# Graph attention in two layers: ScalarE compares the last two steps of two supertiles with one instruction

**Profile.** How to read it: one execution, slowest core, us unless ns; L and a number is a source line. 1 busy time by engine, 2 the same in 40 slices (tenths; PEclk the granted TensorE clock), 3 DMA queues, 4 the chain that set the end, 5 groups by cost and what they waited for, 6 DMA issues and landing times.

```text
span 421.2 us, 11741 instructions
## 1 busy us (share of the span) xinstructions
PE 396.4 (94%) x4386; PEld 385.2 (91%) x4386; DVE 358.5 (85%) x707; ACT 383.7 (91%) x609; POOL 267.7 (64%) x323
## 2 busy tenths in 40 slices
PE   4999999999999999999999999999999999999970
PEld 2998899999999999999998989999999999999960
DVE  3799889998888988888989988998989888888683
ACT  4998998989989899998999899999999999999930
POOL 4744296594977959597681218576768586776731
PEclk9999999999999999999999999999999999999995
DMA  7999949999999999999800000000000000000000
GB/s 136 103 105 105 86 33 96 104 72 91 76 103 101 73 104 70 102 81 93 70 15 0 14 15 2 2 26 2 27 2 26 2 25 0 25 0 26 2 26 16
DMA packets 39165, 21.67 MB, mean 51 GB/s; under 512 B 2128, under 2 KB 39120, under 8 KB 39120
## 3 DMA queue, kind: packets, MB, share of 16 engines
q0 software_dynamic: 33792, 16.78, 51.2%
q1 hardware_dynamic: 4240, 3.25, 2.6%
q10 hardware_dynamic: 1088, 1.05, 0.7%
HBM read 69.31 MB, written 2.10 MB: 170 GB/s over the span
## 4 chain that ended last, share of the span: by engine, by line
PE 48%; DVE 14%; issue 12%; POOL 11%; ACT 11%; DMA 2%; DVEq 0%; ACTq 0%; POOLq 0%
PE acc L1412 43%; ACT neg L732 10%; DVE neg L961 4%; DVE pos L973 2%; DMA enc<-in_adj 2%; PE tb L1308 2%; DVE split L944 2%; POOL scr L417 1%; POOL scr L398 1%; POOL scr L414 1%; POOL scr L396 1%; PE srcb L1471 1%; POOL scr L425 1%; DVE bst L1004 1%; DVE packs L818 1%
## 5 line engine op out<-in xcount | busy, mean ns | idle before, releaser
L732 ACT ACTIVATE neg<-srcb,dcol 128x512 int8<-128x512 f32 x512 | 357.0, 1227 | 0.0
L1412 PE MATMUL acc<-wmov,pos 128*128 128x195 bf16 x2000 | 348.7, 246 | 5.0 <-DVE pos L973 3.2
L1412 PE MATMUL acc<-wmov,neg 128*128 128x195 bf16 x2000 | 348.7, 249 | 0.0
L1412 PEld LDWEIGHTS acc<-wmov,pos 128*128 128x128 fp8e5 x2000 | 196.9, 98 | 10.4 <-DVE pos L973 6.8
L1412 PEld LDWEIGHTS acc<-wmov,neg 128*128 128x128 fp8e5 x2000 | 193.9, 97 | 2.8 <-issue 1.0
L961 DVE SCALAR_TENSOR_TENSOR neg<-mask_t,neg 128x512 uint32<-128x512 uint32 x128 | 100.0, 781 | 20.7 <-ACT neg L732 19.3
L973 DVE SCALAR_TENSOR_TENSOR pos<-mask_t,neg 128x512 uint32<-128x512 uint32 x128 | 103.0, 805 | 13.4 <-PE acc L1412 0.5
L543 POOL DMA_DIRECT2D enc<-in_adj x64 | 49.2, 771 | 10.3 <-PE tb L1308 5.3
L396 POOL TENSOR_TENSOR scr<-scr,acol 128x260 f32<-128x260 f32 x14 | 13.3, 950 | 56.7 <-issue 41.4
L989 DVE TENSOR_REDUCE scr<-acc 128x130 f32<-128x390 f32 x60 | 30.3, 553 | 0.6 <-PE acc L1412 0.5
L379 POOL TENSOR_TENSOR split<-val,bcol 128x520 f32<-128x520 f32 x15 | 16.0, 1069 | 22.7 <-DVE scr L443 11.5
(11 more groups left out here) (157 smaller groups left out, 331.7 us busy)
## 6 DMA issues: line engine op xcount, KB each, us to landing
enc<-in_adj POOLq DMA_DIRECT2D x64, 256.0 KB, 10.9
x_chunks<-in_x ACTq DMA_DIRECT2D x4, 256.0 KB, 5.5
x_rows<-xout SPq DMA_DIRECT2D x8, 128.0 KB, 5.7
resid<-x_rows SPq DMA_DIRECT2D x8, 128.0 KB, 2.1
out<-xout SPq DMA_DIRECT2D x8, 128.0 KB, 1.7
resid<-in_a SPq DMA_DIRECT2D x1, 64.0 KB, 4.4
ablk<-in_a SPq DMA_DIRECT2D x4, 0.2 KB, 5.5
resid<-in_w SPq DMA_DIRECT2D x2, 16.0 KB, 6.6
```

Source lines behind the costliest of these rows:

```text
L732: ins = nc.scalar.activation(neg[:, k % SR, :, b], srcb[:, q % 2, :], ACT.Sign, bias=dcol[:, layer, c:c + 1])
L1412: ins = nc.tensor.matmul(acc[t][:, side * WP:side * WP + WC], m[:, t * P:(t + 1) * P, b], wmov[:, layer, c, side * WP:side * WP + WC], sta ...
```

**Old kernel.**

| | us |
|---|---|
| median of three runs | 422.62 |
| the profiled execution's own time | 423.16 |
| its span in the profile | 421.2 |
| TensorE matmul busy | 396.4 (94%) |
| TensorE weight load busy | 385.2 (91%) |
| ScalarE busy | 383.7 (91%) |
| VectorE busy | 358.5 (85%) |
| GpSimd busy | 267.7 (64%) |

**Reference program.**

```python
def _L0_gnn_ref(h, adj, a):
    src = h @ a[:D, 0]
    dst = h @ a[D:, 0]
    e = src[:, None] + dst[None, :]
    e = jnp.where(e > 0, e, 0.01 * e)
    e = jnp.where(adj > 0, e, NEG_INF)
    return jax.nn.softmax(e, axis=1) @ h

def _L1_gnn_ref(h, adj, W, a):
    Wh = h @ W
    e = (Wh @ a[:F_OUT, 0])[:, None] + (Wh @ a[F_OUT:, 0])[None, :]
    e = jax.nn.leaky_relu(e, negative_slope=0.2)
    scores = jnp.where(adj > 0, e, NEG_INF)
    return jax.nn.elu(jax.nn.softmax(scores, axis=1) @ Wh)

x = _layernorm(x + _L0_gnn_ref(x, adj, a0))
x = _layernorm(x + _L1_gnn_ref(x, adj, W, a1))
```

**Modification.**

`WP`, the pitch of one side in `wmov` and in the accumulators, goes from 196 to 200; still 195 columns of it are used. In the supertile pairs (1, 2), (3, 4) and (5, 6) of each layer, the odd one's steps 6 and 7 are compared together with those of the even one: one instruction reads both banks of `srcb`, 1024 elements, and writes two slots of the ring of signs. The ring has ten slots; slots 8 and 9 take steps 6 and 7 of odd supertiles. In the even supertile those two steps have no compare. The odd one's step 6 waits until the next bank has been spread too, and the counts of `signs` that others wait for are reckoned by new functions.

```diff
--- before.py
+++ after.py
@@ -18,8 +18,10 @@
 PD = F + 2
 SPLIT = 3
 WC = SPLIT * FD
-WP = WC + 1
+WP = 200
 SR = 8
+TWICE = 2
+UNITS = KB - TWICE // 2
 MR = 4
 SLOPE = (0.01, 0.2)
 EPS = 1e-5
@@ -84,7 +86,7 @@
         enc = sb("enc", [P, NU, TI, UW], F32)
         packs = sb("packs", [P, 2, TI, P], U32)
         odd = sb("odd", [P, TI * P], U32)
-        neg = sb("neg", [P, SR, ROWS, NB], I8)
+        neg = sb("neg", [P, SR + TWICE, ROWS, NB], I8)
         pos = sb("pos", [P, MR, ROWS, NB], I8)
         wmov = sb("wmov", [P, 2, KB * NB, 2 * WP], BF16)
         vsum = sb("vsum", [P, 2, F], F32)
@@ -296,6 +298,29 @@
         def is_odd(q):
             return int(q % 2)
 
+        def leads_pair(q):
+
+            return is_odd(q) and not is_last(q)
+
+        def ends_pair(q):
+            return not is_odd(q) and not is_first(q)
+
+        def sign_slot(q, k):
+
+            return k + TWICE if is_odd(q) and k >= KB - TWICE else k
+
+        def sets_before(layer, q):
+
+
+            per_layer = 2 * KB + 3 * 2 * UNITS
+            if is_first(q):
+                return per_layer * layer
+            return per_layer * layer + KB + UNITS * (q - 1) + (0 if is_odd(q) else KB - UNITS)
+
+        def sets_with(layer, q, k):
+
+            return sets_before(layer, q - 1 if ends_pair(q) and k >= KB - TWICE else q) + k + 1
+
         def all_supertiles(eng, body):
 
 
@@ -716,8 +741,14 @@
             def compare(layer, q, k, blocks=range(NB)):
                 Q = NQ * layer + q
                 u = KB * Q + k
+                both = leads_pair(q) and k >= KB - TWICE
+                if ends_pair(q) and k >= KB - TWICE:
+                    return
                 if blocks[0] == 0:
-                    if k == 0:
+                    if both and k == KB - TWICE:
+
+                        act.wait_ge(spread, Q + 2)
+                    elif k == 0:
 
                         act.wait_ge(spread, Q + 1)
                     if layer == 0 and is_first(q):
@@ -729,8 +760,13 @@
                     apart(act, q)
                 for b in blocks:
                     c = NB * k + b
-                    ins = nc.scalar.activation(neg[:, k % SR, :, b], srcb[:, q % 2, :], ACT.Sign,
-                                               bias=dcol[:, layer, c:c + 1])
+                    if both:
+
+                        ins = nc.scalar.activation(neg[:, k:k + TWICE + 1:TWICE, :, b], srcb[:, :, :], ACT.Sign,
+                                                   bias=dcol[:, layer, c:c + 1])
+                    else:
+                        ins = nc.scalar.activation(neg[:, sign_slot(q, k), :, b], srcb[:, q % 2, :], ACT.Sign,
+                                                   bias=dcol[:, layer, c:c + 1])
                 if blocks[-1] == NB - 1:
                     ins.then_inc(signs, 1)
 
@@ -954,12 +990,13 @@
                 u = KB * (NQ * layer + q) + k
                 m, bit = mask_at(k)
 
-                dve.wait_ge(signs, u + 1)
+                dve.wait_ge(signs, sets_with(layer, q, k))
                 if layer == 0:
 
                     dve.wait_ge(masked, k + 1 if is_first(q) else pieces(q, m))
-                nc.vector.scalar_tensor_tensor(neg32[:, k % SR, :], mask_t[:, q, m, :], BIT[bit],
-                                               neg32[:, k % SR, :], ALU.bitwise_and, ALU.bitwise_and)\
+                slot = sign_slot(q, k)
+                nc.vector.scalar_tensor_tensor(neg32[:, slot, :], mask_t[:, q, m, :], BIT[bit],
+                                               neg32[:, slot, :], ALU.bitwise_and, ALU.bitwise_and)\
                     .then_inc(negs, 1)
 
             def positive(layer, q, k):
@@ -971,7 +1008,7 @@
 
                 dve.wait_ge(negs, u + 1)
                 nc.vector.scalar_tensor_tensor(pos32[:, k % MR, :], mask_t[:, q, m, :], BIT[bit],
-                                               neg32[:, k % SR, :], ALU.bitwise_and, ALU.bitwise_xor)\
+                                               neg32[:, sign_slot(q, k), :], ALU.bitwise_and, ALU.bitwise_xor)\
                     .then_inc(poss, 1)
 
             def sum_parts(layer, q, Q, tiles=range(TI)):
@@ -1317,12 +1354,12 @@
                 pe.wait_ge(packed, pairs(q, m))
                 turn_words(packs[:, m % 2, :, :].bitcast(F32), pieces(q, m) - 1)
 
-            def spread_rows(Q, bank):
+            def spread_rows(Q, bank, layer, q):
 
                 pe.wait_ge(scur_set, Q + 1)
 
                 if later(Q - 1):
-                    pe.wait_ge(signs, KB * (Q - 1))
+                    pe.wait_ge(signs, sets_before(layer, q))
                 elif Q == 1:
                     pe.wait_ge(proj_set, 2)
                 for t in range(TI):
@@ -1330,19 +1367,19 @@
                                               ident[:, :])
                 ins.then_inc(spread, 1)
 
-            def spread_parts(layer, Q, bank):
+            def spread_parts(layer, Q, bank, q):
 
                 pe.wait_ge(scur_set, Q + 1)
                 pe.wait_ge(srows_set, layer + 1)
-                pe.wait_ge(signs, KB * (Q - 1))
+                pe.wait_ge(signs, sets_before(layer, q))
                 apart(pe, Q)
                 nc.tensor.matmul(srcb[:, bank, :], selcur[:, 0:1].broadcast_to([SROWS, P]), srows[:, :],
                                  start=True, stop=True).then_inc(spread, 1)
 
-            def turn_parts(layer, Q):
+            def turn_parts(layer, q):
 
                 pe.wait_ge(sparts_set, 4 * (layer + 1))
-                pe.wait_ge(signs, KB * Q)
+                pe.wait_ge(signs, sets_before(layer, q))
                 for t in range(TI):
                     ins = nc.tensor.matmul(srcb[0:SROWS, 1, t * P:(t + 1) * P], sparts[:, t, :], ident16[:, :],
                                            start=True, stop=True)
@@ -1406,7 +1443,7 @@
                         apart(pe, q)
                     for b in range(NB):
                         c = NB * k + b
-                        for side, m in enumerate((pos8[:, k % MR], neg8[:, k % SR])):
+                        for side, m in enumerate((pos8[:, k % MR], neg8[:, sign_slot(q, k)])):
                             first = k == 0 and b == 0 and side == 0
                             last = k == KB - 1 and b == NB - 1 and side == 1
                             ins = nc.tensor.matmul(
@@ -1420,7 +1457,7 @@
 
                 for b in range(NB):
                     c = NB * k + b
-                    for side, m in enumerate((pos8[:, k % MR], neg8[:, k % SR])):
+                    for side, m in enumerate((pos8[:, k % MR], neg8[:, sign_slot(NQ - 1, k)])):
                         last = k == KB - 1 and b == NB - 1 and side == 1
                         ins = nc.tensor.matmul(
                             acc[t][:, side * WP:side * WP + WC], m[:, t * P:(t + 1) * P, b],
@@ -1515,7 +1552,7 @@
                             nc.tensor.matmul(pg[:, 0:2 * F], share[:, :].broadcast_to([P, P]), vsum[:, :, :],
                                              start=True, stop=True).then_inc(mean_ps, 1)
                         if is_third(q) and k == 1:
-                            turn_parts(layer, Q)
+                            turn_parts(layer, q)
                         if layer == 0 and is_third(q) and k == 2:
                             spread_stat(1)
                         if layer == 0 and done is not None:
@@ -1536,11 +1573,11 @@
                         nc.tensor.transpose(pg[0:1, P:2 * P], ok[:, 0:1], ident[:, :]).then_inc(ok_turned, 1)
                     if k == (5 if layer == 0 and is_first(q) else 3):
                         if not is_last(q) and by_rows(q + 1):
-                            spread_parts(layer, Q + 1, (q + 1) % 2)
+                            spread_parts(layer, Q + 1, (q + 1) % 2, q)
                         elif not is_last(q):
-                            spread_rows(Q + 1, (q + 1) % 2)
+                            spread_rows(Q + 1, (q + 1) % 2, layer, q)
                         elif layer == 0:
-                            spread_rows(NQ, 0)
+                            spread_rows(NQ, 0, 0, q)
                     if layer == 1 and is_last(q) and k >= KB - ENDING:
                         if k == KB - ENDING:
                             last_steps()
```

More of the change, by code:

```diff
@@ L1483, in _ @@
             spread_stat(0)
-            spread_rows(0, 0)
+            spread_rows(0, 0, 0, 0)
             turn_single(0)
```

**Forecast.** TensorE was taken to bound the kernel, with ScalarE level. Losses of about 7 us and at most 5 us by layer, less slack, a larger lead and 2.0 us of waits, left about 5 us: 427.5 us, range 419 to 435 us.

**After the run.** Change in run time: +4.0%.

The changed kernel takes 438.88 us (median of four runs, 437.31 to 442.19 us) against 422.69 us before (four runs, 421.61 to 423.94 us): the ratio is 1.0405, with a 95% interval of 1.0372 to 1.0439. It is 16.2 us slower. The forecast was 427.5 us, with a range of 419 to 435 us.

A forecast was written before the change was run, and what follows sets the result against it.

The forecast's parts named there:

- the lead which ScalarE gains in the even supertile is kept in part: Second layer, pairs after the first: part of the lead saved in the even supertile stays, so about 1 us is lost.
- ScalarE's copy of the finished rows: First layer, after step 7: the copy comes 4.2 us late, so TensorE waits about 1.7 us before projecting the turned rows.
- TensorE bounds the kernel and ScalarE's saving is off the path: From 290 to 330 us TensorE is always busy; the 7 us that merging frees on ScalarE is hardly wanted.
- A merged instruction takes 1.2 us and the second merged step comes 4.2 us late: ScalarE, odd supertiles: a merged step takes 4.8 us where 2.7 us did, so the second arrives about 4.2 us late.
- The first layer loses up to 7 us: First layer, three pairs: TensorE waits about 1.7 us for the copy and about 1 us for the next step.
- The first pair of the second layer loses up to 3 us: Second layer, first pair: step 7's positive side is made at 270.63 us, TensorE would start it near 271.8 us.
- later pairs lose only about 1 us: Second layer, pairs after the first: about 1 us lost, in a layer total of 5 us at most.
- the 2.0 us of waits at the end: Last steps of the kernel: 2.0 us of existing waits may go, taken off the loss.
- slack in the other pairs and a larger lead: Both layers: these take back some of the about 7 us and at most 5 us lost, leaving about 5 us.
- The wider pitch counts for nothing: Pitch of a side: it moves neither columns nor bytes read, so no time was counted for it.
- the 0.15 us estimated: ScalarE's compares: each of 48 merged instructions frees about 0.15 us, 7 us in all, off the path.

**Why the prediction was wrong.**

The direction was right, and so was the way in which time is lost: merged compares end late, and TensorE waits for them. One step failed, that the lead which ScalarE gains in the even supertile is kept in part, and with it the size: 5 us of loss were forecast (427.5 us, with a range up to 435 us), and 16.2 us were measured (438.88 us).

The main cause of the measured outcome is that the compares of two steps come late where TensorE has no time to spare. A merged step ends after 5.0 us instead of 2.7 us, and two of them stand in a row. In the second layer TensorE then waits 3.8 us in the first pair and 2.4 to 2.5 us in each later one, where it had no wait before. In the first layer it waits 0.5, 1.5 and 1.9 us for ScalarE's copy of the finished rows, and in the two later pairs together 2.0 us for the positive side and for VectorE's sums, for 0.9 us before. All its waits for the positive side grew from 3.2 to 13.2 us, and 4.0 us for that copy came on top. With one step merged instead of two the kernel took 425.24 us, 2.6 us over before by the ratio. With the order kept and each merged compare made by two instructions of 512 elements it took 444.12 us. So the order costs, and not the instruction of 1024 elements. With the new pitch alone it took 421.51 us against 423.15 us. With the merged steps in the second layer alone it took 432.15 us, so both layers lose.

Point by point:

- TensorE bounds the kernel and ScalarE's saving is off the path: right. ScalarE is 5.8 us less busy after the change and the kernel is slower.
- A merged instruction takes 1.2 us and the second merged step comes 4.2 us late: nearly right. It takes 1.25 us, and the step comes 4.6 us late (twice 5.0 less 2.7 us).
- The first layer loses up to 7 us: right in size. By the traces it lost 7.8 us. The prediction's own terms, 1.7 and 1 us in each of three pairs, give 8.1 us and not 7.
- ScalarE's copy of the finished rows was named as the way of that loss. It is one face of it. With the copy moved between the two merged steps TensorE no longer waited for it, but waited 2.24 us for step 7 instead, and the kernel took 441.95 us.
- The first pair of the second layer loses up to 3 us: right. It lost 3.2 us.
- In the second layer later pairs lose only about 1 us, since the lead that ScalarE gains in the even supertile is kept in part: this step failed. They lost 3.0 and 3.2 us (46.8 and 47.2 us a pair, for 43.8 and 44.0 us). ScalarE saves two steps in the even supertile, runs on, and then stands idle for 3.2 to 3.3 us right ahead of the next merged steps. Two things hold it there: TensorE fills the second bank of `srcb` only at its own step 3, 2.4 to 2.5 us after ScalarE is free, and an exponential waits 0.8 us longer still for GpSimd's epilogue. So ScalarE begins the merged steps with little more lead than in the first pair. With that exponential moved behind the merged step 6 and the bank filled at TensorE's step 1 the kernel took 431.79 us, and TensorE's waits in the two later pairs were gone. What each of the two edits gives alone was not measured.
- In the first layer ScalarE's timeline shows the same loss of lead through two other waits in each of the two later even supertiles, 1.5 us for VectorE and 3.9 us for the rows that TensorE turns. No run moved these waits, so here the cause is read from the trace and not tested.
- The terms added up to 12 us, less the 2.0 us of waits at the end, which did go in part (1.6 us by the traces). From the 10 us left another 5 us were struck off for "slack in the other pairs and a larger lead". No row stood behind that, and it is the failed step a second time: no such lead came to TensorE. With the terms as they stood the forecast would have been 432.7 us, with some 4 us more for the later pairs about 437 us.
- The wider pitch counts for nothing: right, with a ratio of 0.9985.
- TensorE's granted clock, of which the prediction says nothing, carries a small part. It fell to half for nearly 4 us after two of the new waits, and by pairs with and without such a stretch one costs 0.4 to 1.1 us, so the two some 1 to 2 us of the 16.2 us. No run isolates this.

The Trainium skill has a sentence on this in "Perfetto Trace Analysis", section "Optimizing Scalar/DVE Operations": where Scalar and Vector aren't saturated but cause bubbles on other engines, "breaking up instructions may allow work to be completed sooner". This case's trace agrees from the other side: joining the compares made each step's signal 2.3 us later, and the bubbles on TensorE appeared. Breaking up the instruction alone, with the signal still given after both halves, did not help (444.12 us). With step 6 compared apart in each supertile, and signalled in its own time, the kernel took 425.24 us. The same section holds that larger operations can help throughput if the engine is saturated. ScalarE looked it, without an idle moment from 290 to 330 us, but TensorE was busy for all of that stretch too.

**What to carry to other kernels.**

Where two engines run level and the later one never waits, joining instructions on the earlier one is a question of when each result is handed over. Compare how much later the consumer gets its part with the slack that it has, and do so for every joined step in a row, not for one. Time saved further on only helps if nothing makes the engine wait in between: go through all that it waits for between the place where it saves time and the place where it needs the lead, the small epilogue instructions on other engines and the filling of a buffer by the consumer itself included. The profile names the wait that ends last; look for the one that ends just before it, since with the first alone removed the second takes its place. And strike nothing off a sum of terms without a row for it.

**What the hardware showed that was not expected.**

A compare of 1024 elements over two banks starts 1.25 us before its follower, one of 512 elements 0.675 us (32 of them in the 21.61 us from 285.20 us before), so joining two saves 0.10 us and not the 0.15 us estimated: 48 of them free 5 us. The Trainium skill, in "ScalarE: Activation LUTs", section "What ACT_TABLE_LOAD costs", gives an ACTIVATE with a pointer bias 280 ns + 0.833 ns an element, of which about 93 ns overlap with the next one. By that page an estimate is 0.61 us for 512 elements and 1.04 us for 1024, a saving of 0.19 us. The traces differ, and the measurement decides: these compares, from PSUM to every fourth byte, take 1.12 ns for each further element ((1.25 - 0.675) / 512).

TensorE's granted clock fell to half, 1.2 GHz, for nearly 4 us after some of the new waits. The windows of TensorE after (us, busy, granted clock, DMA share, GB/s) around the wait that ends at 377.04 us, whose line stands first:

```profile
377.04 0.24 PE L1449 MATMUL acc<-wmov,pos 128*128 128x195 bf16 x1 [2.36 <-DVE pos L1010]
...
376.00:377.00 1.00, 0.00 (x0) 1.00 0.00 0
377.00:378.00 1.00, 0.96 (x9) 0.76 0.39 131
378.00:379.00 1.00, 1.00 (x8) 0.50 0.41 131
379.00:380.00 1.00, 1.00 (x8) 0.50 0.00 0
380.00:381.00 1.00, 1.00 (x9) 0.53 0.00 0
381.00:382.00 1.00, 1.00 (x15) 1.00 0.00 0
```

The wait of 2.36 us before it was no longer than the one of 2.35 us that ended at 330.24 us, after which the clock stayed whole. Such a stretch costs little here: the pair with it took 47.2 us, the one without 46.8 us, and pairs of the kernel with the copy between the merged steps, where the code is the same, took 0.9 and 1.1 us more with it than those of the changed kernel without. The changed kernel's trace has two such stretches after new waits, and that of the kernel with the copy between the merged steps has five. The changed kernel's has one of 10 us at 12 us too, which the trace of the pitch alone also has, at the same span as before; the trace of before has none until the matmuls are over. The Trainium skill, in "TensorE: Matmul & The Clock Gate", section "What's actually happening", has 1.2 and 2.4 GHz as the only two levels and idleness as what brings the lower one; the trace agrees on the levels, with a granted clock of 0.50 or 1.00 and the mixed values only in slices that hold the step, and in that both late stretches follow a wait of TensorE (1.90 and 2.36 us), while not every wait as long has one behind it.
